# Row copies of the first query and key parts issued by ScalarE, and fills of ones waited for elsewhere

## The edit

ScalarE issues the copies that read part 0 of the queries (three DMAs) and of the keys (three DMAs) behind the rounding that makes that part. For that it waits until its own rounding has ended and until the row tile is free. SyncE keeps the other six copies and the mask rows. SyncE no longer waits for the fills of ones ahead of the copies: the fill of `k_rows` is waited for only ahead of the mask rows, and that of `q_rows` by TensorE ahead of the first plain scores. DVE fills `q_rows0` before its first step and `q_rows1` in step 2, as before.

```diff
+        def rows_free(eng, passed, g):
+            if g.live:
+                for half in range(2):
+                    alone(eng, passed, shifted_mm[half], g.count(GB, -GB))
+
+        def place(eng, g, which, part):
+            for n in [n for n, pair in enumerate(PAIRS) if pair[which] == part]:
+                rows, parts, rows_in = ((q_rows, q_parts, q_rows_in), (k_rows, k_parts, k_rows_in))[which]
+                eng.dma_start(rows[g.parity][n:ROWS_PRODUCTS:len(PAIRS), :, :].rearrange("d h t -> d (h t)"),
+                             parts[:, part, :, :].rearrange("p a t -> p (a t)")).then_inc(rows_in[g.parity], 16)
...
-            def rows_free(g):
-                if g.live:
-                    for half in range(2):
-                        alone(sp, sp_passed, shifted_mm[half], g.count(GB, -GB))
+            def mask_rows(g):
+                if g.live:
                     if g.first(2):
                         sp.wait_ge(k_rows_set, g.at + 1)
-                        sp.wait_ge(q_rows_set, g.at + 1)
-
-            def mask_rows(g):
-                if g.live:
                     alone(sp, sp_passed, mask_parts_done, g.count(1, 1))
...
             def run_step(st):
                 g = [st.group(lag) for lag in range(8)]
                 pack(g[5])
-                rows_free(g[3])
-                query_rows(g[3], 0)
-                key_rows(g[3], 0)
+                rows_free(sp, sp_passed, g[3])
                 store(g[7])
...
                     nc.scalar.activation(q_parts[:, 0, :, :], q_rest[:, :, :], ACT.Copy).then_inc(q_hi_done, 1)
+                    rows_free(act, act_passed, g)
+                    alone(act, act_passed, q_hi_done, g.count(1, 1))
+                    place(act, g, 0, 0)
 
             def keys_top(g):
                 if g.live:
                     alone(act, act_passed, k_out, g.count(1, 1))
                     alone(act, act_passed, k_rows_in[1 - g.parity], g.half(112, 112, before=1))
                     nc.scalar.activation(k_parts[:, 0, :, :], k_rest[:, :, :], ACT.Copy).then_inc(k_hi_done, 1)
+                    alone(act, act_passed, k_hi_done, g.count(1, 1))
+                    place(act, g, 1, 0)
...
                 if st.k == 2 and not st.in_loop:
-                    set_query_ones(0)
                     set_query_ones(1)
                 query_statistics(g[0])
...
+            set_query_ones(0)
             over_steps(dve, 6, run_step)
...
                     if j == 0 and half == 0:
+                        if g.first(2):
+                            pe.wait_ge(q_rows_set, g.at + 1)
                         until(pe, q_rows_in[g.parity], g.half(96, 96))
```

More of the change, by code:

```diff
@@ L283, in mask_rows @@
                                  mask_parts[:, :].unsqueeze(1).to_broadcast((3, HEADS, T))).then_inc(k_rows_in[g.parity], 16)
[L285 to L289, removed]
             def query_rows(g, part):
                 if g.live:
[L293 to L297, removed]
+                    alone(sp, sp_passed, q_split, g.count(3, part + 1))
+                    place(sp, g, 0, part)
             def key_rows(g, part):
                 if g.live:
[L301 to L305, removed]
+                    alone(sp, sp_passed, k_split, g.count(3, part + 1))
+                    place(sp, g, 1, part)
             def run_step(st):
```

## What the kernel has to compute

```
x = x + attention(values=ctx, keys=ctx, query=layernorm(x), mask)   # softmax(q k^T / 4) v, then Wo, bo
x = x + relu(layernorm(x) @ W1 + b1) @ W2 + b2                      # W1: 256 x 1024, W2: 1024 x 256
```

## The kernel as it stood

| what | value |
|---|---|
| time, median of 3 runs | 872.61 us (872.15 to 872.81) |
| profiled execution | 872.9 us, span 871.1 us |
| PE busy over the span | 818.5 us (94%) |
| ACT busy over the span | 518.7 us (60%) |
| DVE, POOL busy | 635.4 us (73%), 527.8 us (61%) |
| PE busy, 393.30 to 418.10 us (one group step) | 24.77 of 24.80 us |
| PE busy, 418.10 to 442.90 us (the next) | 24.80 of 24.80 us |
| ACT busy in the same two steps | 15.81 and 15.92 us |

### Its profile

How to read it: one execution, slowest core, us unless ns; L and a number is a source line. 1 busy time by engine, 2 the same in 40 slices (tenths; PEclk the granted TensorE clock), 3 DMA queues, 4 the chain that set the end, 5 groups by cost and what they waited for, 6 DMA issues and landing times.

```text
span 871.1 us, 27476 instructions
## 1 busy us (share of the span) xinstructions
PE 818.5 (94%) x9024; PEld 771.4 (89%) x9024; DVE 635.4 (73%) x1163; ACT 518.7 (60%) x967; POOL 527.8 (61%) x685
## 2 busy tenths in 40 slices
PE   3557999999999999999999999999999999999987
PEld 3446899999999999999999999999999999999887
DVE  4337877777887788778878887787788777876642
ACT  4225666666676666666766666666666666665533
POOL 7327767666666775666667756566677665665330
PEclk9578999999999999999999999999999999999999
DMA  5445444434544444445445444444444444433110
GB/s 139 147 137 171 130 131 142 147 114 135 144 128 119 144 145 142 122 123 146 129 117 146 146 141 119 125 147 129 117 146 146 136 121 123 139 105 113 50 50 26
DMA packets 106503, 110.52 MB, mean 127 GB/s; under 512 B 13664, under 2 KB 93408, under 8 KB 106208
## 3 DMA queue, kind: packets, MB, share of 16 engines
q1 hardware_dynamic: 103200, 109.23, 42.8%
q10 hardware_dynamic: 3264, 0.79, 0.4%
HBM read 32.91 MB, written 8.39 MB: 47 GB/s over the span
## 4 chain that ended last, share of the span: by engine, by line
PE 89%; issue 3%; DVE 2%; POOL 2%; ACT 2%; DMA 1%; SPq 1%; POOLq 0%; DVEq 0%; ACTq 0%
PE bank_A L780 31%; PE bank_C L780 17%; PE bank_B L780 16%; PE scores L790 13%; PE attn_ps L824 7%; PE bank_C L834 4%; PE attn_ps L805 1%; DMA q_rows<-max_rows 1%; SPq L288 1%; DVE scores L640 1%; ACT probs L540 0%; POOL k_rows L354 0%; POOL n_var L421 0%; ACT hid_hi L563 0%; DMA k_rows<-mask_parts 0%
## 5 line engine op out<-in xcount | busy, mean ns | idle before, releaser
L640 DVE TENSOR_REDUCE scores<-scores 128x8 f32<-128x1024 f32 x128 | 157.4, 1230 | 32.5 <-PE scores L790 23.4
L540 ACT ACTIVATE probs<-scores 128x1024 f32<-128x1024 f32 x128 | 124.1, 1022 | 57.0 <-PE scores L790 57.0
L780 PE MATMUL bank_A<-w_hi,hid_lo 128*128 128x256 f32 x512 | 148.5, 290 | 1.6 <-DVE hid_lo L671 0.8
L780 PE MATMUL bank_A<-w_lo,hid_hi 128*128 128x256 f32 x512 | 144.5, 282 | 0.0
L780 PE MATMUL bank_A<-w_hi,hid_hi 128*128 128x256 f32 x512 | 144.3, 282 | 0.0
L421 POOL TENSOR_SCALAR c_var<-c_mv 128x2 f32<-128x2 f32 x32 | 6.1, 191 | 192.6 <-DVE c_mv L628 192.6
L698 DVE RECIPROCAL denom<-denom 128x256 f32<-128x256 f32 x64 | 111.2, 1739 | 2.2 <-DMA denom<-attn_raw 2.2
L780 PEld LDWEIGHTS bank_A<-w_hi,hid_lo 128*128 128x128 f32 x512 | 97.1, 190 | 8.3 <-issue 6.1
L780 PEld LDWEIGHTS bank_A<-w_lo,hid_hi 128*128 128x128 f32 x512 | 97.0, 189 | 0.0
L780 PEld LDWEIGHTS bank_A<-w_hi,hid_hi 128*128 128x128 f32 x512 | 96.9, 189 | 0.0
L790 PE MATMUL scores<-k_rows,q_rows 99*128 99x128 bf16 x1024 | 77.6, 226 | 11.6 <-DMA k_rows<-mask_parts 4.2
(11 more groups left out here) (118 smaller groups left out, 2607.6 us busy)
## 6 DMA issues: line engine op xcount, KB each, us to landing
q_rows<-q_parts SPq DMA_DIRECT2D x192, 128.0 KB, 2.4
k_rows<-k_parts SPq DMA_DIRECT2D x192, 128.0 KB
x_in<-in_x SPq DMA_DIRECT2D x32, 256.0 KB, 3.2
ctx_in<-in_ctx_t SPq DMA_DIRECT2D x32, 256.0 KB, 3.4
x_res<-in_x SPq DMA_DIRECT2D x32, 256.0 KB, 2.7
numer<-attn_raw SPq DMA_DIRECT2D x32, 256.0 KB, 2.4
denom<-attn_raw SPq DMA_DIRECT2D x32, 256.0 KB, 2.4
out<-x_bias SPq DMA_DIRECT2D x32, 256.0 KB, 2.3
```

The source lines that it names most:

```text
L540: nc.scalar.activation(probs[:, half * 8:half * 8 + 8, :], scores[half][:, :, :], ACT.Exp, scale=SCORE_SCALE).then_inc(probs_done[half], 1)
L640: nc.vector.tensor_reduce(minus_max[:, half * 8:half * 8 + 8], scores[half][:, :, :], axis=AX.X, op=ALU.max, negate=True).then_inc(max_don ...
L780: ins = nc.tensor.matmul(out_ap, lhs(a, k), rhs(b, k), start=first and n == 0, stop=last and n == len(runs) - 1)
```

## Measured

New time over old: 1.117, so slower.

The changed kernel takes 974.52 us, the median of four runs (972.61 to 977.54), against 872.57 us for the kernel before on the same chip: a ratio of 1.117, with a 95% interval of 1.115 to 1.120. It is 102 us slower. I had forecast 935 us, so the direction held and the size did not. The profiled execution took 977.5 us, with a span of 975.7 us.

The account below looks back on a forecast made before the run. TensorE was taken to set the loop's time, with no free time in a 24.8 us step. 872.6 us before, plus 72 lost to waits, minus 9 from the fill, gave 935.6; forecast 935 us, range 908 to 960.

Parts of the forecast that it names:

- TensorE sets the loop and has no free time in it: In the loop, TensorE fills the whole 24.8 us group step, so a change can only cost there.
- An issue takes 0.64 us and blocks ScalarE: In ScalarE's in-order stream, six DMA issues a step, 0.64 us each, were taken to block what follows.
- TensorE stands still for 2.4 us a step: Before the plain scores, TensorE waits about 2.4 us for the late exponential: 30 x 2.4 = 72 us lost.
- A step costs its wait and nothing else: In the loop, ScalarE catches up in the rest of the step, so only 2.4 us was counted once a step.
- The fill of the pipeline gives back 9 us: In the pipeline fill, waits of 4.21 and 3.46 us behind SyncE's stalled row copies shrink: 9 us gained.
- The strongest way to the other side: On ScalarE, issues overlap its work or slack takes them, leaving only the fill's gain: about 863 us; chance of faster 0.06.
- upper part: Top of the range: issues nearer to 0.73 us, six adding 0.5 us a step, 15 us in all.

## Looking back

### Why the prediction missed the size, and what the cause is

The main cause: six DMA issues in a step, each 0.64 us in ScalarE's in-order stream, delay the exponential that TensorE's next scores need, and TensorE, which sets the loop, stands still. With the row copies back on SyncE and the moved fills kept, the kernel took 861.97 us; with all six issues on ScalarE 974.52 us. The issues cost 112.5 us, the fills gave back 9.7 us.

- **TensorE sets the loop and has no free time in it.** Right for the kernel before: 24.80 of 24.80 us busy. After, ScalarE's list sets one stretch of it, from the transpose of the maxima to the next plain scores: with 1.9 us of extra matmuls put there, a step took about 28.1 us, no longer than the 28.15 us of a full-clock step without them. In the rest of the step ScalarE catches up, as forecast: it waited 1.83 us for that transpose.
- **An issue takes 0.64 us and blocks ScalarE.** Right: 1.91 and 1.87 us for three, and no activation during them. The Trainium skill, DMA: Bandwidth & Descriptors, section "Issuing engines are not separate DMA queues", says that DMAs started on several engines at once save only the sequencer's time to start them. The trace agrees that this time is what moved, and here it is dear on one sequencer and nearly free on the other: SyncE's issues were off TensorE's path in the loop.
- **TensorE stands still for 2.4 us a step.** The mechanism was right, the term too small. At full clock a step grew from 24.93 us (two steps before, on average) to 28.15 us, so by 3.2 us. From TensorE's transpose of the maxima to its plain scores it is 10.32 us instead of 7.29 (459.59 to 469.91, 412.31 to 419.60): 3.0 us, of which TensorE waits 0.52 us for the late transposed norm and 2.15 us for the exponential. The prediction allowed 2.05 us for three issues with the gaps around them; from the end of a rounding to the next activation it is 2.32 us (query issues) and 2.21 us (key issues), for the profile shows 0.1 us between a rounding and its first issue, and 0.30 and 0.23 us behind the last. The rest are smaller gaps, ahead of the query rounding and behind the exponential. Another 0.2 us lie in the rest of the step. Over 30 steps this term is 96 us instead of 72.
- **A step costs its wait and nothing else.** The step that failed: it puts the price of TensorE's standing still, beyond the wait itself, at nothing. The low clock stood neither in the sum nor in the range. After the wait of 2.14 us the granted clock fell to 0.50, the 1.2 GHz level, for over 3 us in ten of 29 steps, which then took about 29.45 us instead of 28.15: some 13 us in all. At full clock, too, TensorE was busy about 0.5 us longer in a step (25.38 us against 24.9), for which no run shows the cause; it is in the 3.2 us above. With TensorE kept busy through the wait, the clock stayed at 1.00 from 100 to 860 us, the mean step was 27.94 us with none of 29.4, and the whole kernel 966.08 us. The Trainium skill, TensorE: Matmul & The Clock Gate, Part 1, says that "the default state is throttled, and activity releases the throttle". The trace agrees in that the clock came back only after further matmuls; but it fell about 1.3 us after the wait had ended, when TensorE was busy again (1.00 from 412.5 to 413.5 us, 0.50 from 414 us on).
- **The fill of the pipeline gives back 9 us.** Right: 9.7 us were measured with the fills alone. The first wait for the mask rows fell from 4.2 to 1.6 us, and the wait of 3.5 us before a later set of scores was gone.
- **The strongest way to the other side was that issues overlap or slack takes them.** They do not overlap. Slack does take part of three issues: ScalarE had waited 1.32 us ahead of the exponential. With only the query copies on ScalarE the kernel took 887.4 us, with only the key copies 897.1 us, so 25.4 and 35.1 us over the fills alone and not 56 each; 12.8 us of the second are waits for maxima rows that landed late, whose cause is open. The second three issues find the slack spent.

With the measured sizes the sum closes to 3 us: 30 steps of 3.2 us are 96 us, the low clock adds 13 us, the fills take 10 us off; 872.6 + 99 = 972 us, against 974.5 measured. The longer wait alone would have given 959 us, the low clock alone 948 us; the two together lie outside a range that ended at 960 us, because its upper part allowed only for dearer issues.

### What to carry to other kernels

A DMA issue is work of the engine that issues it, although the busy column does not show it: lay issues and the gaps around them end to end along that engine's list up to the next instruction that another engine waits for, and take off only the wait that stood there before. The slack is spent once, so here a second block of issues cost more than the first. Where the limiting TensorE will stand still in every step, look for stretches of a low granted clock behind the waits, and put them into the range.

### What the runs showed of the hardware that I had not expected

- One wait of 2.14 us in a step of 28 us, with one of 0.52 us some 1.7 us before it, was enough for the granted clock to fall to 0.50 in ten of 29 steps. Most of the other steps had the same two waits and kept 1.00; why is open. With the exponentials ahead of the key rounding the waits came in pieces of at most 0.8 us, about as much in sum (0.47, 0.65, 0.77 and 0.27 us in one step), and no step of the loop was lengthened by a low clock.
- With the key copies on ScalarE the 12 KB of maxima rows, issued there later in the step, took 3.06 us to land; before, TensorE had found them there 2.63 us after the issue. From 300 to 800 us of all seven traces TensorE waited for maxima rows only in steps in which SyncE had issued the 24 KB of mask rows 0.3 to 0.5 us ahead of them, and never where it issued them behind. The kernel before has one such step (mask rows at 775.32, maxima rows at 775.77), and there TensorE waited 0.33 us too, while with all six issues on ScalarE some steps of that order had no wait. No run changed the order alone, so the cause stays open.
